# Two edits to VectorE's mask work in a two-layer graph attention kernel: a mask made a step later, and another made with one operation instead of two

## The chip, the cores and the metric

The kernel runs on one core of a Trainium2 chip. The metric is the device time in microseconds (us) of one execution. The engines are named as the profile names them: PE is TensorE (PEld its weight loads), DVE is VectorE, ACT is ScalarE, POOL is GpSimd, SP is SyncE, which here only issues DMAs. The kernel before took 1187.78 us (median of three runs, 1187.69 to 1188.09).

## The reference

There are 32 graphs of 256 nodes with 256 features each, float32, and for each graph a boolean adjacency matrix of 256 x 256. Two layers of masked attention run one after the other, with 8 heads of 64 in layer 0 and 4 heads of 64 in layer 1:

```python
h = max(layernorm(x), 0)
x = x + layer0(h, adj)
h = max(layernorm(x), 0)
x = x + layer1(h, adj)

# layer0(x, graph_mask): a second layernorm, with gamma and beta, then
scores = einsum('bihd,bjhd->bhij', q, k) * 64 ** -0.5
mask   = graph_mask | eye(256)               # layer 0 always keeps the diagonal
scores = where(mask, scores, -1e9)
out    = softmax(scores) @ v @ w_out.T + b_out

# layer1(x, adjacency_mask): no layernorm of its own
sim = where(adjacency_mask, sim, -finfo.max)  # layer 1 has no forced diagonal
out = softmax(sim) @ v @ Wo + bo
```

## The kernel before

**Turns and steps.** One loop runs over turns n = -1 to 33, and the same loop is written out by hand for every engine. A turn has three steps of attention over four heads: S = 3n and S = 3n+1 are the two halves of layer 0 of graph n, S = 3n+2 is layer 1 of graph n-1. So at any time layer 0 of one graph and layer 1 of the graph before it are under way. Between the attention steps stand "jobs": projections of queries and keys ("qk0", 0 to 3 and "qk1", 0 and 1: one pair of heads each), of values ("v0", "v1"), the output projections ("out0", "out1") and the transposes of the normalized input ("turn0", "turn1"). Each engine executes its own list in the order in which it is written, and waits on semaphores where it needs another engine's result. There is no planner: what stands ahead of an instruction on its engine is done before it.

**PE** does, in each step: `attend` of two steps back (probabilities times values, L732), `score` of this step (L757), the jobs (L782, transposes in L854), and `turn_probs`, the transposes of the previous step's probabilities (L774). Products run as three float32r passes of a high part and a low part. `score` takes two pairs of heads, one after the other, 24 matmuls in all, and waits for the pair's `qk` job to be drained, that is for its low part.

**ACT** makes the exponentials (L391), copies transposed probabilities out of PSUM (L400), and makes the high part of each projection (`qk_hi`, L421 and L423; `attn_hi`, L407).

**DVE** makes the low part (`qk_lo`, L591 and L595; `attn_lo`, L528), takes the scores with the mask and finds their maximum (`take_scores`, L508), inverts the sums (L522), runs the layernorms (`norm1_apply`, the two instructions of L580, writes h1; `norm0_x`, `norm0_relu` and `norm0_apply` belong to layer 0 of the next graph), adds the residuals (L615, L621) and makes the two masks:

- `make_mask0`, late in step 3n+2: one operation (L637) turns the bytes of `adj0` into 0 or -3.0e38 in `mask_new`, a second (L640) takes the larger of that and `off_diagonal`, which is 0 on the diagonal and -3.0e38 elsewhere. `mask0` serves both layer 0 steps of the next turn.
- `make_mask1`, late in step 3n: one operation (L647) of the first kind, from `adj1`. `mask1` serves step 3n+2 of the same turn.

In step 3n DVE's list ends with `norm1_apply(n - 1)`, `make_mask1(n - 1)`, `job(n, ("qk0", 3))`; step 3n+1 then has `attended_low`, `take_scores(S, (0, 1))`, the low part of turn1, `take_scores(S, (2, 3))`, and so on. `job(n, ("qk0", 3))` is the low part that the second pair of `score(3n + 1)` waits for.

**POOL** multiplies the probabilities by the inverted sums (`normalize`, L303), adds the biases (`residual`, L340 and L349) and computes the layernorm scales (L310, L313 and L320 to L330).

**SP** issues the loads and stores in one list per turn: x of graph n+1 (after `relu_written`), adj0 of graph n+1 (L266, after `mask_new_written`), x of graph n a second time (L273), adj1 of graph n (L276, after `mask1_written`), and the store of graph n-2 (L279).

Of the kernel before, what the change touches and what calls it, by code (L numbers as in the profile page):

```python
# [5 lines left out]
ALU = mybir.AluOpType  # L6
# [3 lines left out]
BF16 = mybir.dt.bfloat16  # L10
U8 = mybir.dt.uint8

P = 128
# [3 lines left out]
MASKED = -3.0e38  # L17
# [3 lines left out]
def graph_attention(nc, x, adj, w0, wo0, w1, wo1, gamma, beta, bias0, bias1, out):  # L21
    G, N, D = x.shape
    T = N // P
# [14 lines left out]
    def exists(g):  # L38
        return 0 <= g < G

    def clamp(g):
        return min(max(g, 0), G)
# [32 lines left out]
    def drained(n, j):  # L75
        return bank_jobs_before(n, j) + job_exists(n, j)
# [8 lines left out]
    def wait_if(eng, semaphore, count):  # L85
        if count > 0:
            eng.wait_ge(semaphore, count)
# [5 lines left out]
    with ExitStack() as ctx:  # L93
        def sb(name, shape, dt=F32):
            return ctx.enter_context(nc.sbuf_tensor(name, shape, dt))
# [4 lines left out]
        def sem(name):  # L100
            return ctx.enter_context(nc.semaphore(name))
# [36 lines left out]
        off_diagonal = sb("off_diagonal", [P, T, N], BF16)  # L138
# [19 lines left out]
        y = sb("y", [P, T, D])  # L158
        adj0 = sb("adj0", [P, T, N], U8)
        adj1 = sb("adj1", [P, T, N], U8)  # L160
        mask_new = sb("mask_new", [P, T, N], BF16)
        mask0 = sb("mask0", [P, T, N], BF16)
        mask1 = sb("mask1", [P, T, N], BF16)

# [37 lines left out]
        cleared = sem("cleared")  # L202
# [17 lines left out]
        h1_written = sem("h1_written")  # L220
        residual0_written = sem("residual0_written")
        residual1_written = sem("residual1_written")
        mask_new_written = sem("mask_new_written")
        mask0_written = sem("mask0_written")
        mask1_written = sem("mask1_written")
        h0T_low = sem("h0T_low")
# [21 lines left out]
        @block.sync  # L248
        def _(sp):
            def load_pair(p):  # L250
                for k in range(K):
                    for half in range(2):
                        at = half * INNER0 + p * PAIR
                        sp.dma_start(w0_raw[:, k, at:at + PAIR], w0_in[:, k, at:at + PAIR]).then_inc(w_loaded[p], 16)

            def one_turn(n):
                if exists(n + 1):
                    wait_if(sp, relu_written, clamp(n + 1))
                    sp.dma_start(x_in[:, :, :], x_d[n + 1]).then_inc(x_loaded, 16)
                if n == FIRST_TURN:  # L260
                    for p in range(PAIRS0):
                        load_pair(p)
                    sp.dma_start(parts[W0_V][0], w0_in[:, :, w0_v]).then_inc(w_loaded[W0_V], 16)
                if exists(n + 1):
                    wait_if(sp, mask_new_written, clamp(n + 1))
                    sp.dma_start(adj0[:, :, :], adj_d[n + 1]).then_inc(adj0_loaded, 16)  # L266
                if n == FIRST_TURN:
                    sp.dma_start(wo0_raw, wo0.rearrange("(k p) c -> p k c", p=P)).then_inc(w_loaded[WO0_ALL], 16)
                    sp.dma_start(w1_raw, w1.rearrange("(k p) c -> p k c", p=P)).then_inc(w_loaded[W1_ALL], 16)
                    sp.dma_start(wo1_raw, wo1.rearrange("(k p) c -> p k c", p=P)).then_inc(w_loaded[WO1_ALL], 16)  # L270
                if exists(n):
                    wait_if(sp, residual0_written, clamp(n))
                    sp.dma_start(x_again[:, :, :], x_d[n]).then_inc(x_again_loaded, 16)  # L273
                if exists(n):
                    wait_if(sp, mask1_written, clamp(n))
                    sp.dma_start(adj1[:, :, :], adj_d[n]).then_inc(adj1_loaded, 16)  # L276
                if exists(n - 2):
                    sp.wait_ge(job_drained[JOBS["out1", 0][0]], drained(n, ("out1", 0)))
                    sp.dma_start(out_d[n - 2], y[:, :, :]).then_inc(y_stored, 16)  # L279

            for n in range(FIRST_TURN, LAST_TURN + 1):
                one_turn(n)
            sp.wait_ge(y_stored, 16 * G)

        @block.gpsimd
        def _(pool):
            pool.memset(identity[:, :], 0.0).then_inc(cleared, 1)
            pool.memset(minus_half[:, :], -0.5).then_inc(cleared, 1)
            pool.memset(eps_tile[:, :], EPS).then_inc(cleared, 1)
            pool.memset(off_diagonal[:, :, :], MASKED).then_inc(cleared, 1)  # L290
            pool.wait_ge(cleared, 4)
            pool.affine_select(out=identity[:, :], in_=identity[:, :], compare_op=ALU.not_equal, fill=1.0,
                               base=0, pattern=[[-1, P]], channel_multiplier=1).then_inc(constants, 1)
# [188 lines left out]
        def _(dve):  # L482
# [50 lines left out]
            def find_moments(source, row, stats_done, moments_done, g):  # L533
                for t in range(T):
                    last = dve.bn_stats(stats[:, row, t, :], source[:, t, :])  # L535
                last.then_inc(stats_done, 1)
                dve.wait_ge(stats_done, g + 1)
                for t in range(T):
                    last = dve.bn_aggr(moments[:, row, t, :], stats[:, row, t, :])  # L539
                last.then_inc(moments_done, 1)  # L540
# [13 lines left out]
            def norm0_relu(g):  # L554
                if not exists(g):
                    return
                dve.wait_ge(relu_written, g + 1)
                find_moments(relu_x, 1, relu_stats, relu_moments, g)
# [10 lines left out]
            def norm1_moments(n):  # L569
                if not exists(n - 1):  # L570
                    return
                dve.wait_ge(job_drained[JOBS["out0", 0][0]], drained(n, ("out0", 0)))
                find_moments(x_mid, 2, mid_stats, mid_moments, n - 1)
# [57 lines left out]
            def make_mask0(g):  # L631
                if not exists(g):
                    return
                if g == 0:
                    dve.wait_ge(constants, 2)
                dve.wait_ge(adj0_loaded, 16 * (g + 1))
                dve.tensor_scalar(mask_new[:, :, :], adj0[:, :, :], -1.0, -MASKED, ALU.add, ALU.mult)\  # L637
                   .then_inc(mask_new_written, 1)
                dve.wait_ge(mask_new_written, g + 1)
                dve.tensor_tensor(mask0[:, :, :], mask_new[:, :, :], off_diagonal[:, :, :], ALU.max)\  # L640
                   .then_inc(mask0_written, 1)

            def make_mask1(g):
                if not exists(g):
                    return
                dve.wait_ge(adj1_loaded, 16 * (g + 1))
                dve.tensor_scalar(mask1[:, :, :], adj1[:, :, :], -1.0, -MASKED, ALU.add, ALU.mult)\  # L647
                   .then_inc(mask1_written, 1)

            for n in range(FIRST_TURN, LAST_TURN + 1):  # L650
                S = STEPS * n
                attended_low(S - 2)
                take_scores(S, (0, 1, 2, 3))
                invert(S, 0)
                job(n, ("qk0", 2))
                invert(S, 1)
                job(n, ("out0", 0))
                norm1_moments(n)
                invert(S, 2)
                if n == 0:  # L660
                    weights_low(W0_V)
                invert(S, 3)
                norm1_apply(n - 1)
                make_mask1(n - 1)
                job(n, ("qk0", 3))
                S = STEPS * n + 1
                attended_low(S - 2)
                take_scores(S, (0, 1))
                job(n, ("turn1", 0))
                take_scores(S, (2, 3))  # L670
                invert(S, 0)
                norm0_x(n + 1)
                invert(S, 1)
                norm0_relu(n + 1)
                job(n, ("qk1", 0))
                invert(S, 2)
                job(n, ("qk1", 1))
                if n == 0:
                    weights_low(WO0_ALL)
                S = STEPS * n + 2  # L680
                if n == FIRST_TURN:
                    weights_low(0)
                norm0_apply(n + 1)
                invert(S - 1, 3)
                attended_low(S - 2)
                if n == FIRST_TURN:
                    weights_low(1)
                take_scores(S, (0, 1))
                job(n, ("turn0", 0))
                take_scores(S, (2, 3))  # L690
                if n == FIRST_TURN:
                    weights_low(2)
                h0_low(n)
                if n == FIRST_TURN:
                    weights_low(3)
                invert(S, 0)
                invert(S, 1)
                job(n, ("out1", 0))
                if n == 0:
                    weights_low(W1_ALL)  # L700
                if n == 1:
                    weights_low(WO1_ALL)
                make_mask0(n + 1)
                job(n, ("qk0", 0))
                invert(S, 2)
                invert(S, 3)
                job(n, ("qk0", 1))
# [209 lines left out]
```

## Time and profile before

| | |
|---|---|
| median of three runs | 1187.78 us |
| profiled execution | 1188.0 us |
| its span, first to last instruction | 1186.3 us |
| mean granted TensorE clock | 0.993 |
| PE busy | 1116.4 us, 94% |
| PEld busy | 981.0 us, 83% |
| DVE busy | 954.4 us, 80% |
| ACT busy | 818.3 us, 69% |
| POOL busy | 558.0 us, 47% |

The span is the time between the first and the last instruction of the profiled execution; 1.7 us of the execution lie around it. Busy times are sums over one engine; engines overlap. A busy share is a mean over the turns: which engine holds the others up is seen only where one waits for another. The steady part consists of turns that look alike, so most rows below come from one turn, at 618 to 656 us.

### The profile page before, as it was taken

The page shows a single profiled execution, that of the slowest core. Times are in us where ns is not written, and L with a number is a line of the kernel's source. Part 1 is how long each engine was busy: PE and PEld are TensorE (multiplying, and loading weights), DVE is VectorE, ACT ScalarE, POOL GpSimd, SP SyncE. Part 2 cuts the span into 40 slices and gives each one's busy share as a digit, 9 for nine tenths or more (in the row PEclk, how much of TensorE's full clock was granted, in tenths as well). Part 3 has the DMA queues.
Part 4 walks back from the last instruction along what each step waited for, and adds up shares of the span by engine and source line. Part 5 has one row for each costly group of instructions (what it writes and reads, how often), then busy time and mean ns, then how long its engine had stood idle before and what let it go on. Part 6 is the DMA issues. An engine that isn't in the chain of part 4 may idle for free.

```text
span 1186.3 us, 28638 instructions
## 1 busy us (share of the span) xinstructions
PE 1116.4 (94%) x9856; PEld 981.0 (83%) x9856; DVE 954.4 (80%) x3464; ACT 818.3 (69%) x2377; POOL 558.0 (47%) x650
## 2 busy tenths in 40 slices
PE   4899999999999999999999999999999999999986
PEld 4778888988888988888988888988888988888975
DVE  6778888788888888888888888888888888888853
ACT  4567676867676867676867676767676767676763
POOL 3344445444545444545444545444545454545442
PEclk9889999999999999999999999999999999999999
DMA  5000011110011110011110011110011110111000
GB/s 158 21 23 14 22 32 32 30 33 12 25 32 33 30 33 11 26 32 32 30 32 9 27 33 33 31 33 7 29 32 33 30 33 5 32 33 33 19 12 19
DMA packets 47886, 34.87 MB, mean 29 GB/s; under 512 B 19584, under 2 KB 46976, under 8 KB 47744
## 3 DMA queue, kind: packets, MB, share of 16 engines
q1 hardware_dynamic: 47168, 32.52, 9.4%
q8 instruction: 81, 1.33, 0.5%
q10 hardware_dynamic: 576, 0.53, 0.1%
q14 instruction: 61, 0.50, 0.1%
HBM read 24.64 MB, written 8.39 MB: 28 GB/s over the span
## 4 chain that ended last, share of the span: by engine, by line
PE 77%; DVE 16%; POOL 3%; issue 2%; ACT 1%; DMA 0%; SPq 0%; POOLq 0%; DVEq 0%
PE jobs L782 43%; PE head L757 11%; PE attended L732 10%; PE head L774 9%; DVE h L580 6%; PE jobs L854 3%; DVE mask L647 3%; DVE stats L535 2%; DVE qk_lo L591 2%; POOL ln_scale L313 2%; DVE x_mid L615 2%; ACT probs L391 1%; DVE moments L539 1%; POOL eps_term L310 1%; DMA weights<-in_w 0%
## 5 line engine op out<-in xcount | busy, mean ns | idle before, releaser
L303 POOL TENSOR_TENSOR probs<-probs,inverse 128x512 f32<-128x512 f32 x384 | 403.2, 1064 | 558.4 <-DVE inverse L522 558.3
L391 ACT ACTIVATE probs<-probs,shift 128x256 f32<-128x256 f32 x768 | 381.2, 501 | 119.6 <-DVE shift L502 119.6
L508 DVE CUSTOM_DVE_ANT_0 probs<-head,mask 128x256 f32<-128x256 f32 x768 | 291.1, 417 | 0.0
L400 ACT ACTIVATE probsT<-head 128x512 f32<-128x512 f32 x384 | 195.4, 592 | 7.0 <-PE head L774 7.0
L774 PE MATMUL head<-identity,probs 128*128 128x128 f32 x1536 | 185.8, 274 | 3.3 <-POOL probs L303 2.8
L732 PE MATMUL attended<-probsT,values 128*64 128x256 f32 x1536 | 188.1, 387 | 0.7 <-ACT probsT L400 0.7
L774 PEld LDWEIGHTS head<-identity,probs 128*128 128x128 f32 x1536 | 172.6, 141 | 9.0 <-POOL probs L303 3.7
L757 PE MATMUL head<-qk_hi 64*128 64x256 f32 x768 | 122.5, 316 | 43.4 <-DVE qk_lo L591 43.0
L782 PE MATMUL jobs<-h0T_hi,weights_hi 128*128 128x256 f32 x512 | 153.1, 299 | 2.7 <-DVE h0T_lo L628 2.6
L732 PEld LDWEIGHTS attended<-probsT,values 128*64 128x64 f32 x1536 | 102.3, 137 | 56.1 <-issue 2.6
L391 ACT ACTIVATION_READ_ACCUMULATOR probs<-probs,shift 128x1 f32 x768 | 147.6, 192 | 0.0
L782 PE MATMUL jobs<-h0T_lo,weights_hi 128*128 128x256 f32 x512 | 144.6, 282 | 0.0
L782 PE MATMUL jobs<-h0T_hi,weights_lo 128*128 128x256 f32 x512 | 144.4, 282 | 0.0
L757 PEld LDWEIGHTS head<-qk_hi 64*128 64x128 f32 x768 | 72.7, 186 | 86.5 <-DVE qk_lo L591 49.9
L407 ACT ACTIVATE attn_hi<-attended 128x512 fp32r<-128x512 f32 x96 | 57.4, 598 | 85.4 <-PE attended L732 85.4
L782 PE MATMUL jobs<-weights_hi,attn_hi 128*128 128x256 f32 x384 | 108.2, 282 | 2.8 <-DVE attn_lo L528 2.8
L528 DVE TENSOR_TENSOR attn_lo<-attended,attn_hi 128x512 fp32r<-128x512 f32 x96 | 65.9, 686 | 54.8 <-ACT attn_hi L407 54.7
L757 PE MATMUL head<-qk_lo,qk_hi 64*128 64x256 f32 x768 | 108.8, 280 | 0.0
L782 PE MATMUL jobs<-weights_hi,attn_lo 128*128 128x256 f32 x384 | 108.4, 282 | 0.0
L782 PE MATMUL jobs<-weights_lo,attn_hi 128*128 128x256 f32 x384 | 108.3, 282 | 0.0
L757 PE MATMUL head<-qk_hi,qk_lo 64*128 64x256 f32 x768 | 108.3, 278 | 0.0
L782 PEld LDWEIGHTS jobs<-h0T_hi,weights_hi 128*128 128x128 f32 x512 | 97.6, 191 | 7.6 <-DVE weights_lo L486 3.0
(74 smaller groups left out, 2543.8 us busy)
## 6 DMA issues: line engine op xcount, KB each, us to landing
x_in<-in_x SPq DMA_DIRECT2D x32, 256.0 KB, 3.2
x_again<-in_x SPq DMA_DIRECT2D x32, 256.0 KB, 3.4
out_x<-y SPq DMA_DIRECT2D x32, 256.0 KB, 2.2
adj<-in_adj SPq DMA_DIRECT2D x64, 64.0 KB, 2.2
weights<-in_w SPq DMA_DIRECT2D x16, 64.0 KB, 2.8
weights<-in_w SPq DMA_DIRECT2D x1, 768.0 KB, 6.9
bias_rows<-in_bias ACTq DMA_DIRECT2D x2, 256.0 KB, 4.6
weights<-in_w SPq DMA_DIRECT2D x1, 512.0 KB, 4.9
```

The lines of the kernel that those rows point to most:

```text
L303: pool.tensor_tensor(head, head, inverse[:, S % 2, h, :].unsqueeze(2).to_broadcast([P, T, N]), ALU.mult).then_inc(probs_written, 1)
L391: last = act.activation(head, head, ACT.Exp, bias=shift[:, S % 2, h, t:t + 1], scale=SCALE, accum_out=sums[:, S % 2, h, t:t + 1])
L400: act.activation(probsT[:, h, :, :], head_bank[h][:, :].rearrange("p (t n) -> p t n", t=T), ACT.Copy).then_inc(probsT_written, 1)
L407: act.activation(attention_output(S, attn0_hi, attn1_hi), attended[:, :].rearrange("p (q n) -> p q n", q=2), ACT.Copy).then_inc(attn_high, 1)
L508: last = dve.tensor_tensor_reduce(out=probs[:, k, h, t, :], in0=head_bank[h][:, t * N:(t + 1) * N], in1=mask[:, t, :], scale=1.0, scalar=L ...
L528: dve.tensor_tensor(attention_output(S, attn0_lo, attn1_lo), attended[:, :].rearrange("p (q n) -> p q n", q=2), attention_output(S, attn0_ ...
L580: last = dve.tensor_scalar(h1[:, t, :], x_mid[:, t, :], moments[:, 2, t, 0:1], ln_scale[:, 1, t:t + 1], ALU.subtract, ALU.mult)
L647: dve.tensor_scalar(mask1[:, :, :], adj1[:, :, :], -1.0, -MASKED, ALU.add, ALU.mult)\
L732: last = pe.matmul(attended[HEAD * e:HEAD * (e + 1), q * N:(q + 1) * N], v, probsT[:, 2 * q + e, t, :], start=(t == 0), stop=(t == T - 1))
L757: last = pe.matmul(head_bank[2 * q + e][:, t * N:(t + 1) * N], a[rows, t * P:(t + 1) * P], k[rows, N:2 * N], start=(c == 0), stop=(c == 2))
L774: last = pe.transpose(head_bank[h][:, c * N + t * P:c * N + (t + 1) * P], probs[:, S % 2, h, t, c * P:(c + 1) * P], identity[:, :])
L782: last = pe.matmul(out_ap, a(c), b(c), start=(c == 0 and m == 0), stop=(c == chunks - 1 and m == 2))
```

## The change

- `make_mask0` becomes one `scalar_tensor_tensor`: (adj0 - 1) * off_diagonal. For that POOL fills `off_diagonal` with +3.0e38 off the diagonal (it keeps 0 on it), and `mask_new` and its semaphore go. SP's load of the next `adj0` waits for `mask0_written` in place of `mask_new_written`.
- `make_mask1(n - 1)` moves on DVE from the end of step 3n, between `norm1_apply` and the low part of ("qk0", 3), to step 3n+1, between `norm0_relu(n + 1)` and the low part of ("qk1", 0). SP's load of the next `adj1` waits for it as before.

```diff
@@ SP
                 if exists(n + 1):
-                    wait_if(sp, mask_new_written, clamp(n + 1))
+                    wait_if(sp, mask0_written, clamp(n + 1))
                     sp.dma_start(adj0[:, :, :], adj_d[n + 1]).then_inc(adj0_loaded, 16)
@@ POOL
-            pool.memset(off_diagonal[:, :, :], MASKED).then_inc(cleared, 1)
+            pool.memset(off_diagonal[:, :, :], -MASKED).then_inc(cleared, 1)
@@ DVE, make_mask0
                 dve.wait_ge(adj0_loaded, 16 * (g + 1))
-                dve.tensor_scalar(mask_new[:, :, :], adj0[:, :, :], -1.0, -MASKED, ALU.add, ALU.mult)\
-                   .then_inc(mask_new_written, 1)
-                dve.wait_ge(mask_new_written, g + 1)
-                dve.tensor_tensor(mask0[:, :, :], mask_new[:, :, :], off_diagonal[:, :, :], ALU.max)\
-                   .then_inc(mask0_written, 1)
+                dve.scalar_tensor_tensor(out=mask0[:, :, :], in0=adj0[:, :, :], scalar=-1.0, in1=off_diagonal[:, :, :],
+                                         op0=ALU.add, op1=ALU.mult).then_inc(mask0_written, 1)
@@ DVE, the loop over turns
                 norm1_apply(n - 1)
-                make_mask1(n - 1)
                 job(n, ("qk0", 3))
                 S = STEPS * n + 1
...
                 norm0_relu(n + 1)
+                make_mask1(n - 1)
                 job(n, ("qk1", 0))
```

## Rows read from the trace of the kernel before

**Rows 1.** The page's chain that ended last, by line: shares of the span.

```profile
PE jobs L782 43%; PE head L757 11%; PE attended L732 10%; PE head L774 9%; DVE h L580 6%; PE jobs L854 3%; DVE mask L647 3%; DVE stats L535 2%; DVE qk_lo L591 2%; POOL ln_scale L313 2%; DVE x_mid L615 2%; ACT probs L391 1%; DVE moments L539 1%; POOL eps_term L310 1%; DMA weights<-in_w 0%
```

**Rows 2.** Waits, whole span: who waited for whom, total us, times, longest us.

```profile
PE head L757 <- DVE qk_lo L591: 43.0, 33, 4.8
```

**Rows 3.** Windows, 100 to 1100 us: length, busy of engines, granted clock, DMA share, GB/s.

```profile
100.00:1100.00 1000.00, 967.11 (x8638) 853.24 (x8638) 832.32 (x3038) 710.03 (x2079) 485.18 (x560) 1.00 0.10 27
```

**Rows 4.** Timeline of PE, `score`: start us, length, form [idle before it <- releaser].

```profile
631.88 0.28 PE L757 MATMUL head<-qk_hi,qk_lo 64*128 64x256 f32 x2
633.33 0.39 PE L757 MATMUL head<-qk_hi 64*128 64x256 f32 x2 [1.18 <-DVE qk_lo L591]
...
644.76 0.28 PE L757 MATMUL head<-qk_hi,qk_lo 64*128 64x256 f32 x2
644.88 0.28 PE L757 MATMUL head<-qk_hi 64*128 64x256 f32 x2
...
655.60 0.39 PE L757 MATMUL head<-qk_hi 64*128 64x256 f32 x2
```

**Rows 5.** Timeline of PE: the same stall in other turns.

```profile
61.16 0.58 PE L757 MATMUL head<-qk_hi 64*128 64x256 f32 x2 [4.77 <-DVE qk_lo L591]
98.91 0.39 PE L757 MATMUL head<-qk_hi 64*128 64x256 f32 x2 [1.18 <-DVE qk_lo L591]
...
1132.07 0.39 PE L757 MATMUL head<-qk_hi 64*128 64x256 f32 x2 [1.18 <-DVE qk_lo L591]
```

**Rows 6.** Timeline of DVE around the mask of layer 1.

```profile
629.08 2.17 DVE L580 TENSOR_SCALAR h<-x_mid,moments,ln_scale 128x256 f32<-128x256 f32 x2 [0.97 <-POOL ln_scale L313]
631.17 1.51 DVE L647 TENSOR_SCALAR mask<-adj 128x512 bf16<-128x512 uint8 x1
632.60 0.68 DVE L591 TENSOR_TENSOR qk_lo<-jobs,qk_hi 128x512 fp32r<-128x512 f32 x1
```

**Rows 7.** Timeline of ACT: the high part that goes with that low part.

```profile
629.40 0.60 ACT L421 ACTIVATE qk_hi<-jobs 128x512 fp32r<-128x512 f32 x1 [0.37 <-PE jobs L782]
```

**Rows 8.** Timeline of POOL at four places of the turn.

```profile
617.03 1.47 POOL L349 TENSOR_TENSOR residual<-x_mid,bias_rows 128x512 f32<-128x512 f32 x1
...
629.01 2.08 POOL L303 TENSOR_TENSOR probs<-probs,inverse 128x512 f32<-128x512 f32 x2
631.06 1.33 POOL L340 TENSOR_TENSOR residual<-x_again,bias_rows 128x512 f32<-128x512 f32 x1
...
639.75 1.04 POOL L303 TENSOR_TENSOR probs<-probs,inverse 128x512 f32<-128x512 f32 x1 [0.66 <-DVE inverse L522]
...
650.44 2.22 POOL L303 TENSOR_TENSOR probs<-probs,inverse 128x512 f32<-128x512 f32 x2 [4.93 <-DVE inverse L522]
```

**Rows 9.** Timeline of DVE: the same kind of low part beside POOL's residual.

```profile
617.55 0.69 DVE L591 TENSOR_TENSOR qk_lo<-jobs,qk_hi 128x512 fp32r<-128x512 f32 x1 [0.21 <-ACT qk_hi L421]
```

**Rows 10.** Timeline of DVE: where the mask of layer 1 goes.

```profile
640.42 0.25 DVE L539 BATCH_NORM_AGGREGATE moments<-stats 128x2 f32<-128x6 f32 x2
641.51 0.69 DVE L595 TENSOR_TENSOR qk_lo<-jobs,qk_hi 128x512 fp32r<-128x512 f32 x1 [0.85 <-ACT qk_hi L423]
...
642.98 0.69 DVE L595 TENSOR_TENSOR qk_lo<-jobs,qk_hi 128x512 fp32r<-128x512 f32 x1 [0.32 <-ACT qk_hi L423]
```

**Rows 11.** Timeline of DVE: the mask of layer 0 and what follows it.

```profile
650.92 0.83 DVE L637 TENSOR_SCALAR mask_new<-adj 128x512 bf16<-128x512 uint8 x1
651.79 1.14 DVE L640 TENSOR_TENSOR mask<-mask_new,off_diagonal 128x512 bf16<-128x512 bf16 x1
653.15 0.69 DVE L591 TENSOR_TENSOR qk_lo<-jobs,qk_hi 128x512 fp32r<-128x512 f32 x1 [0.21 <-ACT qk_hi L421]
```

**Rows 12.** Single lines of DVE, whole span: ns min/median/max, first and last start, form.

```profile
L647 DVE TENSOR_SCALAR mask<-adj x32: 419/1503/1509, 59.0 to 1160.1; 128x512 bf16<-128x512 uint8 x32
L599 DVE SCALAR_TENSOR_TENSOR h1T_lo<-jobs,h1T_hi x32: 690/692/693, 64.5 to 1161.6; 128x512 fp32r<-128x512 f32 x32
```

**Rows 13.** Timeline of SP: the load of adj1 behind the mask.

```profile
632.70 0.37 SPq L276 DMA_DIRECT2D adj<-in_adj  x1
```

More of the change, by code:

```diff
@@ L160, in graph_attention @@
         adj1 = sb("adj1", [P, T, N], U8)
-        mask_new = sb("mask_new", [P, T, N], BF16)
         mask0 = sb("mask0", [P, T, N], BF16)
@@ L222, in graph_attention @@
         residual1_written = sem("residual1_written")
-        mask_new_written = sem("mask_new_written")
         mask0_written = sem("mask0_written")
```

## The prediction

> **What bounds the kernel now.** I read the page's chain first. It runs mainly through PE (L782, L757, L732, L774), but a part of it is DVE and POOL work: h L580 6%, the mask of L647 3%, qk_lo L591 2% [rows 1]. So PE sets the pace nearly everywhere, and at one place something makes it wait. The waits name the place: PE's `score` (L757) waits for qk_lo of L591 33 times, 43.0 us in all [rows 2]. Then the window from 100 to 1100 us: PE is busy for 967.11 of 1000 us at a granted clock of 1.00 [rows 3]; the idle 32.9 us are 28 turns x 1.18 us, one such stall per turn and nothing else. The single turn shows it: the last matmuls of the first pair of `score` start at 631.88, those of the second pair at 633.33 [rows 4]. In a `score` without a stall the second pair follows 0.12 us behind (644.76, 644.88) [rows 4]. So the stall costs 1.45 - 0.12 = 1.33 us; the 1.18 that the profile calls idle leaves out the modelled tail of the matmul before. It is the same in 30 turns, from 98.91 to 1132.07 us, and turn 1 has a longer one, 4.77 us at 61.16 [rows 5].
>
> What ends it is the order of DVE's list: h (629.08, two instructions, 2.17 us), then the mask of layer 1 (631.17, 1.51 us), then qk_lo (632.60, 0.68 us), then PE at 633.33 [rows 4, 6]. ACT's half for this pair was ready at 629.40 + 0.60 = 630.00 [rows 7]. So qk_lo waits for nothing but its turn on DVE, and the mask stands between.
>
> **The move of the mask of layer 1.** What goes: qk_lo starts where the mask started, at 631.17 in place of 632.60, 1.43 us earlier. From qk_lo's start to PE's start the rows have 633.33 - 632.60 = 0.73 us, so the second pair can start at 631.90. PE wants it at 631.88 + 0.12 = 632.00. The whole 1.33 us goes, with 0.10 us to spare. h is what is late next: the chain from out0 over the layernorm to h and qk_lo will end almost together with PE's own work, so a small rest of stall, 0.1 us or so in a turn, is the likeliest error (30 x 0.1 = 3 us).
>
> That qk_lo keeps its 0.68 us in the new place has to be shown, because POOL's residual (L340) runs from 631.06 to 632.39, and the mask seems to have waited for it: it took 1503 ns in the median and 419 at best [rows 8, 12]. h has the same look: its two halves last 2.17 us beside POOL's two `normalize` of 2.08 us [rows 6, 8]. But a qk_lo of the same line ran from 617.55, right inside POOL's other residual (617.03, 1.47 us), in 0.69 us [rows 8, 9]. So this form isn't held by POOL. The bounds are 0.68 and, if it were held, a start after 632.39; I take 0.68.
>
> What comes in: the mask in step 3n+1, behind `norm0_relu`, at about 640.6 where the batch-norm rows end (640.42 + 0.25 for two, 0.08 overlapped) [rows 10]. DVE then idles for 0.85 us until ACT gives the high part of the next job, at 641.51 [rows 10]. The cost lies between 0.42 us (the best) and 1.51 (the worst) [rows 12]. POOL's `normalize` that began at 639.75 ends at 640.79 [rows 8], so I take 0.2 + 0.42 = 0.6, which ends at 641.2 and is hidden. With 1.51 it ends at 642.1: the first qk_lo of L595 is 0.5 us late, and the second, due at 642.98, is not, since the first needs 0.69 us and one inversion stands between. PE asks for the second of these low parts at 644.88 and for the first some six steps of 0.12 us sooner, at about 644.1 [rows 4], while the second is ready at 643.67 [rows 10]. The mask would have to last about 2.8 us before PE notices. Cost on the path: 0 at both ends.
>
> Its DMA: SP issues the next adj1 at 632.70, just behind the mask [rows 13]; it will do so some 8.5 us later. That load is for a mask that is made a turn later, over 30 us away, and the next entries of SP's list wait for the end of step 3n+2 in any case. 0.
>
> In turn 1 the stall of 4.77 us is longer than what goes, so the full 1.43 us is saved. In turn 32 there is no `score(3n+1)` and nothing to save.
>
> **The merged mask of layer 0.** Two operations, 650.92 to 652.93, go [rows 11]. The new one is a scalar_tensor_tensor on 512 columns; the trace has this operation only with PSUM and float32, 692 ns [rows 12]. The next thing on DVE is qk_lo at 653.15, after 0.21 us idle until ACT has its half [rows 11]: DVE has 653.15 - 650.92 = 2.2 us for the mask, whatever it takes. Below 0.69 us nothing is won, since ACT is last there. Above 2.2 us qk_lo moves, and PE wants it at 655.60 [rows 4]: 653.15 + 0.69 leaves 1.7 us more. So the price is 0 up to 3.9 us. SP's load of adj0 now waits for the end of this one operation, about when it waited for the first of the two. 0.
>
> A rule of the Trainium skill speaks against the merged form (SBUF — State Buffer, "Who interferes with whom"): a VectorE instruction with two inputs in SBUF contends with a GpSimd instruction that reads SBUF, and whichever comes second is held until the first has ended. The row of L599 has one of its inputs in PSUM, so by the rule its 0.69 us can't be carried over, while L640, with two inputs in SBUF, took 1.14 us beside `normalize`, as the rule says [rows 8, 11]. By the rule the new mask would be held behind the `normalize` that runs from 650.44 and, at worst, also behind the next one (to 652.66) and a residual of 1.47 us, and end near 654.8, within the 3.9 us by a hair. The sum is the same by either; the rule is why the slower rival below has a chance at all.
>
> **The sum.** 30 turns x 1.33 + 1.43 = 41.3 us. The profiled execution took 1188.0 us (span 1186.3, and 1.7 around it); the median of the runs is 0.2 us less. 1188.0 - 41.3 = 1146.7.
>
> **Rivals.**
>
> *A rest of the stall stays.* h and qk_lo end 0.1 us ahead of PE's need; if a wait of 0.1 to 0.4 us stays in each turn, 3 to 12 us are given back: 1150 to 1159. For it: the thin margin. Against it: the 29 turns between 98.91 and 1132.07 have stalls of 1.17 or 1.18 us, so nothing here jitters.
>
> *qk_lo is held by POOL's residual in the mask's place.* It would run from 632.39, so PE would start at 633.1, 0.2 us earlier than now: 30 x 0.2 + 1.4 = 7 us, 1180. Against it: the row at 617.55.
>
> *The move does nothing:* qk_lo waits for something that the profile hides, and the time stays at 1187 to 1188. For it: nothing but that releasers are inferred. Against it: DVE shows no idle time between mask and qk_lo, and ACT's half is 2.6 us old.
>
> *Slower: the merged mask outlasts its cover.* Its place is between `job(n, ("out1", 0))` and the low part of ("qk0", 0), on which the first pair of `score` in the next turn waits. It costs nothing up to 3.9 us, and it decides from 3.9 + 1.33 = 5.2 us, where its stall eats the gain; at 6 us the kernel would be 32 x 0.8 = 25 us slower, some 1210. For it: bytes and 16-bit in one such operation stand nowhere in this trace. Against it: the byte input alone costs 419 ns at best, and 5.2 us are over seven times L599.
>
> **Chances.** The forecast (1145 to 1150) 0.83; a rest of the stall (1150 to 1159) 0.10; held by POOL 0.02; no change 0.02; slower 0.03. The range from 1145 to 1156 holds the first and most of the second: at most 1.5 us below the sum, since PE has no other idle time in the window, and 9 above it. About 0.2%, 2.4 us, is what a measurement of this kernel tells from no change: faster 0.95, same 0.02, slower 0.03.
>
> **What would show it.** PE's waits for L591 fall from 43 us to those of the start-up; PE's busy share between 100 and 1100 us rises to about 1000 of 1000; starts of the same matmul lie 34.3 us apart in place of 35.6 ((1132.07 - 98.91) / 29 = 35.63 [rows 5]); L647 starts in step 3n+1, lasts 0.4 to 0.7 us, and the idle time before L595 shrinks by that; the chain has no L647. The forecast is wrong if PE still waits over 0.2 us in each turn at the second pair, for L591 or for another, if L595 begins to hold PE, or if the new mask lasts over 3.9 us.

## The result and the profile after

The changed kernel takes 1142.68 us (median of 4 runs, 1142.01 to 1144.45), the kernel before 1187.74 us beside it (median of 4): ratio 0.9632, 95% interval 0.962 to 0.9644. That is 45.1 us less by the medians. I had forecast 1146.7, with a range from 1145 to 1156: the direction and the place were right, the gain came out 3.8 us larger than the sum, and the time lies 2.3 us below the range.

The chain of the changed kernel, by engine and by line; it answers to [rows 1]:

```profile
PE 95%; DVE 2%; ACT 2%; DMA 0%; issue 0%; POOL 0%; SPq 0%; POOLq 0%; DVEq 0%
PE jobs L777 48%; PE attended L727 16%; PE head L769 14%; PE head L752 13%; PE jobs L849 3%; ACT probs L389 1%; DMA weights<-in_w 0%; DVE probs L506 0%; DVE weights_lo L484 0%; ACT probsT L398 0%; ACT attn_hi L405 0%; DVE attn_lo L526 0%; POOL probs L301 0%; DVE h L563 0%; DVE qk_lo L589 0%
```

The mask, the layernorm and POOL's scale have left it; PE alone sets the pace. (Lines are up to five lower than before: L589 was L591, L642 was L647, L752 was L757, L849 was L854. Runs with lines put in have numbers of their own: the low part of "qk0" is L593 in those with columns added and L590 in those with masks repeated.) The window answers to [rows 3], with the same columns, and the waits to [rows 2]:

```profile
100.00:1060.00 960.00, 960.00 (x8652) 852.49 (x8651) 779.38 (x3010) 711.54 (x2079) 495.27 (x562) 1.00 0.10 28
```

```profile
PE head L752 <- DVE qk_lo L589: 6.3, 3, 3.4
```

The profile has PE busy for all of the 960 us. Its three waits for L589 that are left lie before 61 us, in the start-up. VectorE in one turn; it answers to [rows 6, 10, 11]:

```profile
591.92 1.10 DVE L635 SCALAR_TENSOR_TENSOR mask<-adj,off_diagonal 128x512 bf16<-128x512 uint8 x1
594.15 0.69 DVE L589 TENSOR_TENSOR qk_lo<-jobs,qk_hi 128x512 fp32r<-128x512 f32 x1 [1.13 <-ACT qk_hi L419]
...
605.68 2.17 DVE L578 TENSOR_SCALAR h<-x_mid,moments,ln_scale 128x256 f32<-128x256 f32 x2 [0.98 <-POOL ln_scale L311]
607.76 0.68 DVE L589 TENSOR_TENSOR qk_lo<-jobs,qk_hi 128x512 fp32r<-128x512 f32 x1
...
615.77 0.49 DVE L642 TENSOR_SCALAR mask<-adj 128x512 bf16<-128x512 uint8 x1
616.68 0.69 DVE L593 TENSOR_TENSOR qk_lo<-jobs,qk_hi 128x512 fp32r<-128x512 f32 x1 [0.42 <-ACT qk_hi L421]
```

and POOL beside that qk_lo:

```profile
607.65 1.34 POOL L338 TENSOR_TENSOR residual<-x_again,bias_rows 128x512 f32<-128x512 f32 x1
```

qk_lo now follows h at once, and keeps its 0.68 us beside POOL's residual. The mask of layer 1 takes 0.49 us in its new place in place of 1.51, and 0.42 us of idle time remain behind it. The merged mask of layer 0 takes 1.10 us, and VectorE then idles for 1.13 us until ACT is ready.

Where the 45.1 us went, from the starts of turn1's transposes in both traces. Turn 2 and turn 31 of the kernel before:

```profile
99.81 0.66 PE L854 MATMUL jobs<-identity,h 128*128 128x128 f32 x4
...
1132.97 0.66 PE L854 MATMUL jobs<-identity,h 128*128 128x128 f32 x4
```

and of the changed kernel:

```profile
96.65 0.66 PE L849 MATMUL jobs<-identity,h 128*128 128x128 f32 x4
...
1087.95 0.66 PE L849 MATMUL jobs<-identity,h 128*128 128x128 f32 x4
```

Over these 29 turns a turn took 1033.16 / 29 = 35.626 us and takes 991.30 / 29 = 34.183: 1.443 us less, 41.9 in all. Up to turn 2 it is 99.81 - 96.65 = 3.2 us less, and behind turn 31 (spans 1186.3 and 1141.2) 0.1. The sum had 1.33 in a turn, 38.6 for the 29, and 2.8 up to turn 2. So 3.3 of the missing 3.8 us lie in the steady turns, 0.11 us in each.

### The profile page after: what moved, and what is told of

Same layout as the page of the kernel before. It is cut to its first block, busy times and chain, and to the rows that moved or that the text cites. A ratio compares the mean times of both kernels' runs of the same rounds, so it can differ in the third digit from the quotient of the medians.

```text
span 1141.2 us, 28606 instructions
## 1 busy us (share of the span) xinstructions
PE 1107.4 (97%) x9856; PEld 978.5 (86%) x9856; DVE 896.2 (79%) x3432; ACT 819.1 (72%) x2377; POOL 567.2 (50%) x650
## 3 DMA queue, kind: packets, MB, share of 16 engines
q8 instruction: 81, 1.33, 0.5%
## 4 chain that ended last, share of the span: by engine, by line
PE 95%; DVE 2%; ACT 2%; DMA 0%; issue 0%; POOL 0%; SPq 0%; POOLq 0%; DVEq 0%
PE jobs L777 48%; PE attended L727 16%; PE head L769 14%; PE head L752 13%; PE jobs L849 3%; ACT probs L389 1%; DMA weights<-in_w 0%; DVE probs L506 0%; DVE weights_lo L484 0%; ACT probsT L398 0%; ACT attn_hi L405 0%; DVE attn_lo L526 0%; POOL probs L301 0%; DVE h L563 0%; DVE qk_lo L589 0%
## 5 line engine op out<-in xcount | busy, mean ns | idle before, releaser
L301 POOL TENSOR_TENSOR probs<-probs,inverse 128x512 f32<-128x512 f32 x384 | 412.0, 1087 | 504.5 <-DVE inverse L520 504.4
L752 PE MATMUL head<-qk_hi 64*128 64x256 f32 x768 | 120.1, 309 | 6.7 <-DVE qk_lo L589 6.3
L589 DVE TENSOR_TENSOR qk_lo<-jobs,qk_hi 128x512 fp32r<-128x512 f32 x128 | 87.5, 684 | 48.5 <-ACT qk_hi L419 48.4
L752 PEld LDWEIGHTS head<-qk_hi 64*128 64x128 f32 x768 | 72.8, 186 | 43.7 <-issue 35.6
L752 PE MATMUL head<-qk_lo,qk_hi 64*128 64x256 f32 x768 | 108.9, 280 | 0.0
L752 PE MATMUL head<-qk_hi,qk_lo 64*128 64x256 f32 x768 | 108.4, 279 | 0.0
```

What stands on the lines that cost most here:

```text
L301: pool.tensor_tensor(head, head, inverse[:, S % 2, h, :].unsqueeze(2).to_broadcast([P, T, N]), ALU.mult).then_inc(probs_written, 1)
L589: dve.tensor_tensor(qk0_lo[:, p, :], jobs[b][:, :], qk0_hi[:, p, :].bitcast(F32), ALU.subtract).then_inc(job_drained[b], 1)
L752: last = pe.matmul(head_bank[2 * q + e][:, t * N:(t + 1) * N], a[rows, t * P:(t + 1) * P], k[rows, N:2 * N], start=(c == 0), stop=(c == 2))
```

## The experiments

A turn below is measured as above, from turn1's transposes in turn 2 to those in turn 31, divided by 29.

| run | us | ratio to the kernel before, 95% | a turn, us |
|---|---|---|---|
| before | | | 35.626 |
| changed kernel | 1142.68 | 0.9632, 0.962 to 0.9644 | 34.183 |
| the move alone | 1141.45 | 0.9618, 0.9605 to 0.9631 | 34.169 |
| the merged mask alone | 1186.59 | 1.0, 0.9991 to 1.0009 | 35.608 |
| 512 columns more before qk_lo | 1163.37 | 0.9803, 0.979 to 0.9816 | 34.815 |
| 128 columns more before qk_lo | 1148.3 | 0.9678, 0.9665 to 0.9691 | 34.388 |
| the move in turn 1 alone | 1185.13 | 0.9987, 0.9979 to 0.9996 | 35.600 |
| masks three times | 1150.48 | 0.9696, 0.9683 to 0.9709 | 34.421 |
| mask of layer 0 six times | 1242.75 | 1.0474, 1.0458 to 1.049 | 37.506 (single ones 36.2 or 37.7) |
| qk_lo first in turn 1 | 1140.15 | 0.9608, 0.9593 to 0.9624 | 34.199 |
| changed kernel again | 1143.01 | 0.9633, 0.962 to 0.9646 | 34.189 |
| qk_lo first in turn 1, again | 1140.43 | 0.9611, 0.9593 to 0.9628 | 34.198 |

**Which of the two edits.** The move alone is the kernel before with:

```diff
                 norm1_apply(n - 1)
-                make_mask1(n - 1)
                 job(n, ("qk0", 3))
...
                 norm0_relu(n + 1)
+                make_mask1(n - 1)
                 job(n, ("qk1", 0))
```

> The kernel before with the mask of layer 1 moved and nothing else changed: the mask of layer 0 keeps its two operations. Theory A (the whole gain is the stall of PE at the second pair, which was worth more than I had counted: the first matmul after a stall is followed by the second only 0.22 us later, in place of 0.12): 1142 to 1144 us, the same as the changed kernel. Theory B (my 1.33 us a turn was right and the merged mask brings the missing 4 us): about 1146.7 us.

The merged mask alone is the changed kernel with these lines the other way round.

> The changed kernel with the mask of layer 1 put back in its old place, so only the mask of layer 0 is merged. Theory A: no change from the kernel before, 1187.0 to 1188.2 us, and PE stalls of 1.17 us in each turn as before. Theory B: about 1184 us.

The move alone gives the whole gain, and the merged mask nothing that can be told from zero. In its trace PE waits for L589 33 times, 42.9 us, as before. Theory B, that the missing 4 us came from the merged mask, is out.

**What a late low part costs.** In the changed kernel, ahead of the low part of pair 3:

```diff
                     dve.wait_ge(high_written, splits_before(n, j) + 1)
+                    if p == 3:
+                        dve.tensor_tensor(spare[:, 0:512], jobs[b][:, 0:512],
+                                          qk0_hi[:, p, 0:512].bitcast(F32), ALU.subtract)
                     dve.tensor_tensor(qk0_lo[:, p, :], jobs[b][:, :], qk0_hi[:, p, :].bitcast(F32),
```

> The changed kernel with one more subtraction on VectorE, of the same 512 columns and into a spare tile, just ahead of the low part that the second pair waits for. It makes that low part 0.61 us late (0.69 us less 0.08 of overlap). Theory A (a stall costs its idle time and about 0.08 us more behind it): 30 x 0.69 + some 0.9 in turn 1 = 21.6 us more than the changed kernel, about 1164.3 us. Theory B (a stall costs its gap alone): 31 x 0.61 = 18.9 us, about 1161.6 us. In the trace, A has 0.22 us between the first and the second group of matmuls of the second pair, B 0.12 to 0.14.

VectorE in one turn of that run, and PE's second `score` there (first pair, second pair with its first and second group, turn1's transposes):

```profile
618.68 0.68 DVE L591 TENSOR_TENSOR spare<-jobs,qk_hi 128x512 f32<-128x512 f32 x1
619.28 0.67 DVE L593 TENSOR_TENSOR qk_lo<-jobs,qk_hi 128x512 fp32r<-128x512 f32 x1
```

```profile
618.68 0.39 PE L756 MATMUL head<-qk_hi 64*128 64x256 f32 x2
...
620.01 0.39 PE L756 MATMUL head<-qk_hi 64*128 64x256 f32 x2 [0.35 <-DVE qk_lo L593]
620.23 0.28 PE L756 MATMUL head<-qk_lo,qk_hi 64*128 64x256 f32 x2
...
620.92 0.66 PE L853 MATMUL jobs<-identity,h 128*128 128x128 f32 x4
```

qk_lo is 0.60 us late. A turn is 34.815 - 34.183 = 0.63 us longer than the changed kernel's (0.65 against the move alone), which lies between theory A's 0.69 and B's 0.61. The times don't separate them: 20.7 us more than the changed kernel, 21.9 more than the move alone, which was timed beside it. From `score` to turn1's transposes it is 620.92 - 618.68 = 2.24 us, and 1.65 in the changed kernel: 0.59 us. (The other 0.04 us of a turn lie outside that stretch, and nothing here accounts for them.) So the restart of theory A is there (0.22 us from the first to the second group), but not on top of the lateness. A third reading, C, fits better: PE loses just what the low part is late. With 128 columns in place of 512:

> The changed kernel with one more subtraction on VectorE, of 128 columns into a spare tile, just ahead of the low part that the second pair waits for: it makes that low part some 0.2 us late in each turn. Theory A (a stall costs its lateness and 0.08 us more): 0.28 us a turn, 8.5 us more than the kernel with the move alone or the changed kernel. Theory C, formed on the run with 512 columns, where 0.60 us of lateness cost 0.61 us in `score` (PE loses just what the low part is late, since after the change it comes with nothing to spare): 0.2 us a turn, some 6 us more. My prediction (0.10 us to spare): 0.1 us a turn, 3 us more.

```profile
611.47 0.28 DVE L591 TENSOR_TENSOR spare<-jobs,qk_hi 128x128 f32<-128x128 f32 x1
611.67 0.67 DVE L593 TENSOR_TENSOR qk_lo<-jobs,qk_hi 128x512 fp32r<-128x512 f32 x1
```

```profile
611.48 0.39 PE L756 MATMUL head<-qk_hi 64*128 64x256 f32 x2
...
612.40 0.38 PE L756 MATMUL head<-qk_hi 64*128 64x256 f32 x2
612.62 0.28 PE L756 MATMUL head<-qk_lo,qk_hi 64*128 64x256 f32 x2
...
613.30 0.66 PE L853 MATMUL jobs<-identity,h 128*128 128x128 f32 x4
```

qk_lo started at 611.67, 0.20 us behind the place that it would have had (611.47), and a turn is 34.388 - 34.183 = 0.21 us longer. That is C's 0.2; A's 0.28 and my own 0.1 are out. The waits of this run hold a lesson of their own: PE waits for L593 three times, all at the start, so none of its rows shows the 0.21 us of the steady turns as idle. The rows of the weight loads (PEld) do: 26 waits, of which 21 lie between 100 and 1060 us, with 3.2 us in all.

```profile
PE head L756 <- DVE qk_lo L593: 6.7, 3, 3.6
PEld head L756 <- DVE qk_lo L593: 10.9, 26, 3.8
```

**Turn 1.** The changed kernel with the new place in turn 1 alone (`if n == 1` there, `if n != 1` in the old place).

> The changed kernel with the mask of layer 1 in the new place in turn 1 alone, and in its old place in all others. Theory A (in turn 1 the shorter stall also shortens the stretch behind it in which the granted clock is 0.5): about 2.1 us less than the kernel before, 1185.6 us; the trace has about 1.3 us less from turn0's transposes of turn 0 (39.3 us in the kernel before) to turn1's (62.7), and 0.85 us less from there to turn0's (75.9). Theory B (only the 1.43 us of the stall go): 1186.3 us, and nothing gained after turn1's transposes.

Theory A fails. PE's longest wait for the low part is 3.4 us in place of 4.8. The first part is there and more (39.34 to 62.74 is 23.4 us in the kernel before; here 38.88 to 60.44, 21.6), but from there on it is 13.67 us against 13.11, longer and not shorter. This stretch scatters from one execution to the next: in two traces of the changed kernel itself it lasts 12.26 us at a granted clock of 0.93, and 13.55 us at 0.83 (61.90 to 74.16, and 60.62 to 74.17). So the 0.85 us less there (13.11 - 12.26), from which theory A was formed, can't be put down to the edit. The time, 1.6 us less (0.5 to 2.5), can't tell 1.4 from 2.1.

**The covers of the two masks.** Both mask operations three times, twice into spare tiles (shown for layer 0; that of layer 1 is repeated in the same way):

```diff
-                dve.scalar_tensor_tensor(out=mask0[:, :, :], in0=adj0[:, :, :], ...
+                for to in (extra[0], extra[1], mask0):
+                    last = dve.scalar_tensor_tensor(out=to[:, :, :], in0=adj0[:, :, :], ...
```

> The changed kernel with both mask operations issued three times, the first two times into spare tiles. My prediction gave the mask of layer 0 a cover of 3.9 us and that of layer 1 one of 2.8 us at their places: three operations of about 1.1, 0.6 and 0.6 us, and of 0.49 and twice 0.35 us, stay within both, so the time is that of the changed kernel, within 1 us. If the two masks were on PE's path at all, 3 us per 0.1 us of it would be lost.

It was 8 us slower than the changed kernel, 0.24 us a turn, a miss. VectorE and POOL in one turn of it:

```profile
595.12 2.55 DVE L637 SCALAR_TENSOR_TENSOR extra<-adj,off_diagonal 128x512 bf16<-128x512 uint8 x2
597.60 1.76 DVE L637 SCALAR_TENSOR_TENSOR mask<-adj,off_diagonal 128x512 bf16<-128x512 uint8 x1
599.28 0.68 DVE L590 TENSOR_TENSOR qk_lo<-jobs,qk_hi 128x512 fp32r<-128x512 f32 x1
```

```profile
594.63 2.49 POOL L302 TENSOR_TENSOR probs<-probs,inverse 128x512 f32<-128x512 f32 x2 [4.94 <-DVE inverse L521]
597.09 1.72 POOL L348 TENSOR_TENSOR residual<-x_mid,bias_rows 128x512 f32<-128x512 f32 x1
```

The operations took not 2.3 us but 4.16 up to qk_lo's start (599.28 - 595.12), each drawn out beside an operation of POOL. 4.16 - 0.24 = 3.92 us: the cover of 3.9 us that the prediction gave this place holds. The mask of layer 1, three times, let the low part of ("qk1", 0), L594 there, start at 620.27, 0.16 us after ACT's half was ready (619.51 + 0.60); `score` did not need it before 622.70, and from turn1's transposes to turn0's it is 11.49 us in the mean, within the 11.46 to 11.50 of the other runs. So it cost nothing that can be seen, but 1.08 us of masks don't test the cover of 2.8 us that the prediction gave that place. Six operations test the cover of layer 0's mask once more:

> The changed kernel with the operation of layer 0's mask issued six times, the first five times into spare tiles. It starts at 591.92 us in the turn shown, and PE's first pair of the next `score` (596.59) needs the low part behind it to start by 595.8: the cover is 3.8 to 3.9 us. Six operations of 0.6 to 1.1 us take 4.2 to 5.5 us. If the cover is as predicted and PE loses just what the low part is late: 0.3 to 1.6 us a turn, 10 to 50 us slower than the changed kernel, with PE waiting at the first pair for L589. If the cover is larger, no change.

```profile
604.11 5.44 DVE L637 SCALAR_TENSOR_TENSOR extra<-adj,off_diagonal 128x512 bf16<-128x512 uint8 x5
609.47 0.68 DVE L637 SCALAR_TENSOR_TENSOR mask<-adj,off_diagonal 128x512 bf16<-128x512 uint8 x1
610.08 0.68 DVE L590 TENSOR_TENSOR qk_lo<-jobs,qk_hi 128x512 fp32r<-128x512 f32 x1
```

Here qk_lo starts 5.97 us behind the first mask operation's start. A turn at a granted clock of 1.00 throughout, from the first pair's start at 87.31 to the next at 123.56, is 36.25 us long, 2.07 more than the changed kernel's: a cover of 5.97 - 2.07 = 3.90 us, the same once more. That makes 30 x 2.07 = 62 us. The other 38 of the 100 us fit the clock: 25 of the 29 turns measured were 1.5 us longer still (last section).

**Faster still?** PE's last wait for pair 3 is in turn 1, 3.4 us. The changed kernel, with in turn 1 alone:

```diff
+                if n == 1:
+                    job(n, ("qk0", 3))
                 norm1_apply(n - 1)
-                job(n, ("qk0", 3))
+                if n != 1:
+                    job(n, ("qk0", 3))
```

> The changed kernel with the low part of pair 3 put ahead of norm1_apply on VectorE in turn 1 alone, where PE still waits 3.4 us for it. ACT's half is ready at 56.67 and VectorE idles from 56.5 to 57.5 us in the changed kernel, so PE can go on at 57.5 in place of 60.3; it then waits for h, which still ends at about 59.7, before turn1's transposes (61.9 now). If the order on VectorE is what holds PE there: some 2 us faster than the changed kernel, about 1140.5 us where that has 1142.7. If h is delayed as much as the low part gains: no change.

```profile
56.14 0.39 PE L755 MATMUL head<-qk_hi 64*128 64x256 f32 x2 [0.51 <-DVE qk_lo L589]
...
58.40 0.66 PE L852 MATMUL jobs<-identity,h 128*128 128x128 f32 x4 [1.28 <-DVE h L578]
```

The wait of 3.4 us is now one of 0.5 for the low part and one of 1.3 for h, 1.6 us less. Both kernels on one chip:

> The changed kernel itself once more, as the partner of the next run on one chip: 0.962 to 0.964 of the kernel before. In its turn 1 PE waits some 3.4 us at the second pair, and I expect a stretch of some microseconds at a granted clock of 0.5 behind it, as in the five traces so far that have a wait of 3.4 us or more there.

> The changed kernel with the low part of pair 3 ahead of norm1_apply in turn 1 alone, beside the changed kernel on the same chip. Its first trace spent 30.9 us from turn0's transposes of turn 0 to those of turn 1, the changed kernel 34.4: if that is the order on VectorE and the clock stretch that goes with the long wait, 2.5 to 3.5 us faster than its partner. If it was the scatter of the start-up (the four other kernels with the mask moved or put back differ by up to 1 us there), under 1 us.

The four runs of the new order took 1138.6 and 1138.7, and 1142.2 and 1143.2; the five of its partner 1142.4 to 1144.1. Both times the median is some 2.5 us below the changed kernel's, but the intervals overlap, so I call it likely and not shown. The second trace had a granted clock of 0.85 from 58 to 62 us and of 0.72 from 62 to 66, the first 1.00 from 39 to 70, with the same two waits. The mean granted clock goes with the time: 0.997 in the four executions of this order that took 1138.0 to 1139.1 us, 0.993 or 0.994 in the four that took 1141.2 to 1143.2, and 0.992 to 0.996 in the nine of the changed kernel. What decides whether the clock falls there isn't known.

## Why the forecast was right in kind and short in size

**Right.** The place: PE's stall at the second pair of `score(3n+1)`, made by VectorE's order and nothing else, and worth the same in every turn. The move removes it, and the chain loses the mask. qk_lo isn't held by POOL in the mask's place. The moved mask is hidden (0.49 us, and 0.42 us left). The merged mask is off the path, with a cover of 3.9 us. The rivals: no stall passed on, no slower mask, no part of the gain left behind.

**Wrong: the size of the stall.** The step that failed is "so the second pair can start at 631.90. PE wants it at 631.88 + 0.12 = 632.00. The whole 1.33 us goes, with 0.10 us to spare." The stall was worth 1.44 us, and nothing was to spare. It could be read in the trace of the kernel before, from the start of a `score` to what PE does behind it, with the stall and without:

```profile
631.17 0.39 PE L757 MATMUL head<-qk_hi 64*128 64x256 f32 x2
...
633.55 0.28 PE L757 MATMUL head<-qk_lo,qk_hi 64*128 64x256 f32 x2
...
634.24 0.66 PE L854 MATMUL jobs<-identity,h 128*128 128x128 f32 x4
...
644.06 0.39 PE L757 MATMUL head<-qk_hi 64*128 64x256 f32 x2
...
645.69 0.66 PE L854 MATMUL jobs<-identity,h 128*128 128x128 f32 x4
```

3.07 us against 1.63. I had compared only the first matmul of the second pair with its unstalled time. Behind a wait the second group comes 0.22 us after the first (633.33 [rows 4], 633.55), in the unstalled pair 0.12: this 0.10 us belongs to the stall. The rows of the weight loads in the same trace show where it comes from:

```profile
631.76 0.19 PEld L757 LDWEIGHTS head<-qk_hi,qk_lo 64*128 64x128 f32 x2
633.33 0.19 PEld L757 LDWEIGHTS head<-qk_hi 64*128 64x128 f32 x2 [1.38 <-DVE qk_lo L591]
...
644.76 0.19 PEld L757 LDWEIGHTS head<-qk_hi 64*128 64x128 f32 x2
```

Without a stall the load for the second pair's first group (644.76) starts 0.12 us ahead of the matmul that it serves (644.88). Behind the wait load and matmul start together, at 633.33. So what wanted the low part first was the load, 0.12 us behind the one before it: at 631.88, and not at 632.00. Against the 631.90 of the prediction nothing is to spare, and 0.02 us of stall are left. That almost the whole stall went was luck in part: with 128 columns, 0.20 us more on VectorE, PE paid the whole of it, where the prediction had the first 0.10 free. In the changed kernel:

```profile
607.76 0.39 PE L752 MATMUL head<-qk_hi 64*128 64x256 f32 x2
...
608.58 0.30 PE L752 MATMUL head<-qk_hi 64*128 64x256 f32 x2
608.72 0.28 PE L752 MATMUL head<-qk_lo,qk_hi 64*128 64x256 f32 x2
...
609.41 0.65 PE L849 MATMUL jobs<-identity,h 128*128 128x128 f32 x4
```

```profile
608.35 0.19 PEld L752 LDWEIGHTS head<-qk_hi,qk_lo 64*128 64x128 f32 x2
608.50 0.19 PEld L752 LDWEIGHTS head<-qk_hi 64*128 64x128 f32 x2
```

1.65 us: the stall is gone but for 0.02, and the load comes 0.15 us behind the one before it in place of 0.12. The second group stands 608.72 - 607.76 = 0.96 us behind qk_lo's start, as it did before (633.55 - 632.60 = 0.95) and with 512 (620.23 - 619.28) and 128 columns more (612.62 - 611.67), 0.95 each. So PE is paced by qk_lo there in all four, in the changed kernel by those 0.02 us alone, and the 1.43 us that qk_lo moved are the gain: 30 x 1.43 + 1.43 = 44.3 us in place of 41.3, which would have given 1143.7. What is left, about 1 us, is no more than the start-up of two executions differs by; no run settles it.

**Wrong: the lower end of the range.** It went only 1.5 us below the sum, "since PE has no other idle time in the window". That took the idle time of the profile as the limit of what a stall can give back. It isn't: PE shows 1.18 us idle for a stall of 1.44, and with 128 columns none at all for 0.21. With the stall at 1.43 us the sum itself, 1143.7, lies below that end.

**The rule on the shared port.** By the row of L599 the merged mask would have taken 0.69 us. It took 684 ns at best, 1101 in the median and 1531 at most, and three in a row took 4.16 us beside POOL's operations; in the run with six the last one, behind POOL's residual, took 0.68 again. By the rule of the Trainium skill that the prediction weighed (SBUF — State Buffer, "Who interferes with whom") it is held behind POOL, and these rows agree. It cost nothing here, for the cover is 3.9 us.

## What to carry to other kernels

Measure a stall from the start of the stalled stage to the start of the next one, against the same stage without it, and not by the idle time of the matmuls: the restart belongs to it, and the weight loads can wait where no matmul shows a wait. If the input that was late is still the last to come after the edit, the gain is the distance by which it moved. An operation that is off the path needs its cover worked out, and repeating it in place until PE loses time measures that cover.

## What the runs showed of the hardware that I had not expected

**With a wait of 2 us in each turn the clock fell in most turns; with one of 1.2 us in none.** With the mask six times, PE waits 1.96 us at the first pair of a turn, and from 0.7 us behind it the same matmuls go at about half the pace, 0.21 us apart in place of 0.12:

```profile
610.81 0.38 PE L755 MATMUL head<-qk_hi 64*128 64x256 f32 x2 [1.96 <-DVE qk_lo L590]
...
611.38 0.33 PE L755 MATMUL head<-qk_lo,qk_hi 64*128 64x256 f32 x2
611.51 0.42 PE L755 MATMUL head<-qk_hi,qk_lo 64*128 64x256 f32 x2
611.72 0.42 PE L755 MATMUL head<-qk_hi 64*128 64x256 f32 x2
611.94 0.42 PE L755 MATMUL head<-qk_lo,qk_hi 64*128 64x256 f32 x2
```

Two turns of that run, one after the other, at 1.00 and at 0.95 (columns as in [rows 3]):

```profile
123.50:159.70 36.20, 34.28 (x308) 30.36 (x308) 32.25 (x114) 25.31 (x74) 18.10 (x20) 1.00 0.10 27
159.70:197.50 37.80, 35.79 (x308) 31.78 (x308) 32.57 (x115) 25.42 (x74) 18.14 (x20) 0.95 0.09 25
```

25 of the 29 turns measured are like the second of these, 1.5 us longer, with part of the turn at the lower of the two levels (1.2 in place of 2.4 GHz). In the kernel before, with 1.18 us idle in each turn, the granted clock is 1.00 over the window [rows 3]. The four turns that kept 1.00 had the same wait, so the wait alone doesn't settle it, and no run here shows what does.

**Executions of one kernel differ at the start-up.** The stretch behind the long wait of turn 1 lasted 12.26 us in one and 13.55 in the other, at granted clocks of 0.93 and 0.83. A comparison of two single traces can't carry a difference of a microsecond there; the length of a steady turn can, since two traces of the changed kernel agree in it to 0.006 us.
